# Moving the transposes of two normalized tiles from TensorE to DMA, between the input loads

## The edit

`NP` goes from 10 to 8. TensorE, VectorE and ScalarE take tiles 8 and 9 out of the TensorE path by their loops over `NP`. SyncE issues the DMA transpose of tile 8 just ahead of the load of x tile 12, and that of tile 9 just ahead of the load of x tile 14; each first waits for ScalarE to have normalized the tile, and the loads behind it in program order wait with it.

```diff
-    NP = 10
+    NP = 8
...
                 e.wait_ge(d_wvb[5], 16)
+            if q == 12:
+                s_norm_transpose(e, 8)
+            if q == 14:
+                s_norm_transpose(e, 9)
             e.dma_start(out=x_t[:, q, :], in_=x_h[q * 128:(q + 1) * 128, :]).then_inc(d_x[q], 16)
-        for q in range(NP, NT):
+        for q in range(NP + 2, NT):
             s_norm_transpose(e, q)
```

## What the kernel has to compute

```python
def attn(x, W):                       # x is a layer-normed input
    kv = x @ W.T
    K, V = kv[..., :d], kv[..., d:]
    scores = einsum('bqd,bkd->bqk', x, K) + causal_mask
    return x + einsum('bqk,bkd->bqd', softmax(scores), V)

def ffn(x, rail_maker, rail_up_proj, w_cproj):
    xr = x.reshape(b, t, 64, 16)
    y = einsum('btri,hrij->bthrj', xr, rail_maker)
    z = einsum('bthrj,hrkj->bthrk', y, rail_up_proj)
    return gelu(z.reshape(b, t, -1)) @ w_cproj.T

x = x + attn(layernorm(x), W)
x = x + ffn(layernorm(x), rail_maker, rail_up_proj, w_cproj)
```

## The kernel as it stood

| | |
|---|---|
| time, median of 3 runs | 1089.7 us |
| time of the profiled execution | 1088.92 us |
| its span, slowest core (core 0) | 1087.4 us |
| spans of the eight cores | 1085.4 to 1087.4 us |
| busy: PE / DVE / ACT / POOL | 1077.1 / 790.3 / 454.4 / 465.3 us |
| granted TensorE clock | 0.999 to 1.000 of full speed |
| DMA moved | 68.00 MB, mean 63 GB/s |

### Profiler output for the unedited kernel

How to read it: one execution, slowest core, us unless ns; L and a number is a source line. 1 busy time by engine, 2 the same in 40 slices (tenths; PEclk the granted TensorE clock), 3 DMA queues, 4 the chain that set the end, 5 groups by cost and what they waited for, 6 DMA issues and landing times.

```text
span 1087.4 us, 17862 instructions; the slowest of 8 cores (1085.4 to 1087.4 us)
## 1 busy us (share of the span) xinstructions
PE 1077.1 (99%) x5444; PEld 473.6 (44%) x5444; DVE 790.3 (73%) x1256; ACT 454.4 (42%) x536; POOL 465.3 (43%) x528
## 2 busy tenths in 40 slices
PE   8999999999999999999999999999999999999998
PEld 5444444444444444444444444444444444444443
DVE  4840365549778887878777878787887778887786
ACT  3634322133444444444444444444444444444442
POOL 5350122247626161626263534344353626162654
PEclk9999999999999999999999999999999999999999
DMA  9794043575250505050413233141505050505034
GB/s 184 224 122 73 13 60 67 88 114 96 41 78 2 78 1 79 1 78 5 75 18 61 33 46 46 33 57 23 76 3 78 1 78 1 79 1 78 1 136 174
DMA packets 71480, 68.00 MB, mean 63 GB/s; under 512 B 44512, under 2 KB 48608, under 8 KB 71136
## 3 DMA queue, kind: packets, MB, share of 16 engines
q0 software_dynamic: 23328, 39.86, 25.1%
q1 hardware_dynamic: 47776, 26.48, 10.1%
q10 hardware_dynamic: 288, 0.52, 0.1%
HBM read 88.08 MB, written 8.39 MB: 89 GB/s over the span
## 4 chain that ended last, share of the span: by engine, by line
PE 96%; DMA 2%; POOL 1%; DVE 1%; issue 0%; ACT 0%; DVEq 0%; ACTq 0%; SPq 0%; POOLq 0%
PE PS L615 72%; PE PS L583 5%; PE PS L554 5%; PE PS L530 5%; PE PS L607 4%; PE PS L517 3%; DMA wv_bf<-wvT 2%; DMA x_t<-x 1%; POOL wv_bf L246 0%; PE PS L537 0%; PE PS L569 0%; PE PS L504 0%; POOL wv_bf L249 0%; DVE vt L848 0%; DVE bnst L829 0%
## 5 line engine op out<-in xcount | busy, mean ns | idle before, releaser
L788 DVE TENSOR_TENSOR x_t<-PS,x_t 128x512 f32<-128x512 f32 x640 | 438.7, 686 | 165.5 <-PE PS L615 163.2
L997 ACT ACTIVATE h<-PS 128x2048 bf16<-128x2048 f32 x128 | 240.3, 1877 | 194.9 <-PE PS L607 194.9
L615 PE MATMUL PS<-T,h 128*128 128x512 bf16 x1024 | 263.5, 380 | 0.0
L351 POOL TENSOR_TENSOR T<-wlo 128x512 bf16<-128x512 bf16 x64 | 71.9, 1151 | 295.7 <-DVE S L822 295.7
L351 POOL TENSOR_TENSOR T<-whi,T 128x512 bf16<-128x512 bf16 x124 | 143.8, 1190 | 57.7 <-DVE S L822 55.5
L969 ACT COPY x_t<-PS 128x512 f32<-128x512 f32 x128 | 74.6, 583 | 184.5 <-PE PS L615 184.5
L615 PEld LDWEIGHTS PS<-T,h 128*128 128x128 bf16 x1024 | 95.1, 98 | 120.2 <-issue 14.0
L615 PE MATMUL PS<-whi,h 128*128 128x512 bf16 x512 | 132.1, 380 | 0.0
L615 PE MATMUL PS<-whi,S 128*128 128x512 bf16 x512 | 131.3, 379 | 0.2
L615 PE MATMUL PS<-wlo,S 128*128 128x512 bf16 x512 | 131.4, 379 | 0.0
L615 PE MATMUL PS<-wlo,h 128*128 128x512 bf16 x512 | 131.4, 379 | 0.0
(11 more groups left out here) (91 smaller groups left out, 932.5 us busy)
## 6 DMA issues: line engine op xcount, KB each, us to landing
wlo<-wcT POOLq DMA_DIRECT2D x64, 256.0 KB, 7.5
whi<-wcT POOLq DMA_DIRECT2D x64, 256.0 KB, 12.2
x_t<-x SPq DMA_DIRECT2D x16, 512.0 KB, 8.3
y<-x_t SPq DMA_DIRECT2D x30, 256.0 KB, 2.3
wv_bf<-wvT POOLq DMA_DIRECT2D x16, 128.0 KB, 14.9
wk_bf<-wkT POOLq DMA_DIRECT2D x16, 128.0 KB, 4.9
abA<-abp POOLq DMA_DIRECT2D x1, 1024.0 KB, 11.6
abB<-abp POOLq DMA_DIRECT2D x1, 1024.0 KB, 16.8
```

The source lines that it names most:

```text
L351: i = e.tensor_tensor(out=out[:, z, :], in0=a[:, z, :], in1=b[:, z, :], op=ALU.subtract)
L615: i = e.matmul(bank(bk), A[:, z, j * 128:(j + 1) * 128], B[:, z, :], start=(first and z == 0), stop=(z == 3), skip_group_check=True)
L788: e.tensor_tensor(out=acc, in0=bank(bk), in1=acc, op=ALU.add).then_inc(v_cpe, 1)
L997: e.activation(out=h[Bk % 2][:, R % 2, :, :, :].rearrange("p z s t -> p z (s t)"), in_=bank(bk, 4).rearrange("p (z k) -> p z k", k=512), f ...
```

## Timing with the edit

Run time stayed within half a per cent, up by 0.28%.

The kernel became slower: 1092.8 us (median of 22 executions) against 1089.6 us for the kernel before, run beside it. The ratio is 1.0028, 95% interval 1.0022 to 1.0035, that is about 3.1 us (0.0028 x 1089.6). The prediction was 1088.9 us in a range of 1088.2 to 1091.0. Medians are over all executions; ratios, ranges of times and counts over cores leave out executions in which some cores ran at a lowered clock throughout, and of the one trace taken in such an execution, that with the loads on GpSimd's queue, only the four undisturbed cores are used.

What follows compares the result with a forecast made beforehand. The prediction took TensorE to bound the kernel where the change acts: 1089.7 - 0.86 = 1088.84 us, with a fraction perhaps lost in a short wait for tile 8. It predicted 1088.9 us, range 1088.2 to 1091.0.

Steps and rivals of the forecast that it cites:

- TensorE saves 0.43 us for each tile, and all of it lies on the path.: Value matmuls on TensorE: dropping 16 identity transposes for tiles 8 and 9 gains 0.43 us each, 0.86 us in all.
- Tile 8 lands at 3.1 to 5.8 us, mostly hidden.: Tile 8's DMA transpose: ready at 43.03 us, landed at 46.1 to 48.8, wanted by TensorE at about 48.3.
- Tile 9 lands at 3.1 to 5.8 us too, ahead of need.: Tile 9's DMA transpose: ready at 45.39 us, landed at 48.5 to 51.2, wanted by TensorE at 51.8.
- Only two loads are queued, so they land at the short end, near 5.3 us.: Late x loads: short end of 5.3 to 13.2 us expected; VectorE reads tile 12 6.9 us after its new issue.
- If it ends slower, loads and transposes hold each other up, tile 12's load comes late, TensorE waits for tile 12, 1092.5 us.: On the one queue: tile 12 lands 6.3 us late, TensorE waits 3.7 us; slower by over 0.2% had chance 0.14.
- the slack: Tile 12: about 2.6 us between its transpose's landing near 59.3 us and TensorE's need near 61.9.

## Looking back

### Why the prediction was wrong

The main cause of the slowdown: the loads of x tiles 12 to 15, 2 MB, were issued from 42 to 46 us on (by core), where before they had all landed by 45.1 to 47.7 us; and in this stretch TensorE now also needs tiles 9 and 10 from DMA transposes. The transposes meet the loads, with the DMA engines 88% busy and more on core 4, and tile 9 landed 5.9 to 10.7 us after its issue, where a transpose that met idle DMA engines had taken 3.1. TensorE, which had waited for no transpose before, waited 0.7 to 4.6 us on every core. With the two transposes kept on DMA and all x loads issued early again, the time was back at 1.0004 of the kernel before (0.9995 to 1.0014); with the loads late and the two transposes back on TensorE it was 0.9997 (0.9988 to 1.0006). It takes both.

Point by point:

- *TensorE saves 0.43 us for each tile, and all of it lies on the path.* Right, in the stretch itself. On core 1 the kernel before took from 39.59 to 75.01 us, 35.42 us, from the start of tile 6's values to the first key matmul. With both transposes on DMA and only x tiles 14 and 15 loaded late, the same core, which waited for nothing, took 39.53 to 74.06, 34.53 us: 0.89 us less, forecast 0.86. Four of the other cores in that run, which waited for no transpose either, took 34.53 to 34.55 us. It is 0.08% of the time, and no comparison of whole kernels shows it: that run's ratio is 0.9999 (0.9989 to 1.0009).
- *Tile 8 lands at 3.1 to 5.8 us, mostly hidden.* Right: 3.2 to 3.6 us, no wait.
- *Tile 9 lands at 3.1 to 5.8 us too, ahead of need.* This step failed. The landings behind it are of transposes with no x load in flight, and the longer ones among them already stood beside small loads (5.4 us beside two of 128 KB). The change itself puts two loads of 512 KB ahead of tile 9 and two behind it, and it took 5.9 to 10.7 us. The forecast had tile 9 ready 0.6 us before its need at the late end, so even a small delay was enough.
- *Only two loads are queued, so they land at the short end, near 5.3 us.* It held for the first load, the one that VectorE reads first: 4.0 to 5.7 us on seven cores, 8.1 on core 4. It failed for the rest: the last of the four took 7.1 to 11.4 us. The second pair joins the first, and both join the transposes. Even with tiles 8 and 9 left to TensorE the four took 3.5 to 8.3.
- *If it ends slower, loads and transposes hold each other up, tile 12's load comes late, TensorE waits for tile 12, 1092.5 us.* That loads and transposes hold each other up was right, and it had 0.14 of the chances. The path was wrong: the stop comes at tile 9 or 10, and no core waited for tile 12. So it is luck that 1092.5 is near the measured 1092.8. The sum has a slip as well: with tile 9 wanted at 51.8 us and 3.47 us for each tile, tile 12 is wanted at 62.2, not 61.9, which makes the slack 2.9 us and the time 1092.2. (Tiles 12 and 13 had been issued at 31.9 and 32.4 us, not near 34; nothing hangs on it.)
- *Not in the forecast: the slowest of eight cores, and the clock.* The typical core lost 1.6 us and the slowest 3.4. On core 4 the wait of 4.6 us was followed by more than 3 us at the 1.2 GHz level, 1.5 us more. The step between weight loads there is 0.42 to 0.43 us, against 0.217 from matmul to matmul at full clock. The Trainium skill, page "TensorE: Matmul & The Clock Gate", section "Wait — 56ns, not 53.3ns?", has 426.7 and 215.7 ns from start to start for 512 columns at the two levels; the trace agrees.

Is it the order in the queue, or what the queues share? Sharing is enough. With the same loads moved to another queue, ScalarE's or GpSimd's, the time got worse (ratios 1.0064 and 1.0090), though SyncE's queue then held only transposes after x tile 11. What being ahead in one queue is worth was not isolated: in the changed kernel tile 8 stood ahead of the loads and landed in 3.2 to 3.6 us, but these were also issued 1.4 us behind it, against 0 us with ScalarE's queue, where it took 7.2 to 12.9. The place ahead is no sure shelter: with tile 9 also put ahead of all four loads, it still took 4.9 to 6.3 us on four cores, and the wait moved on to tile 10 (2.0 to 3.7 us, ratio 1.0043). The Trainium skill, page "DMA: Bandwidth & Descriptors", section "Issuing engines are not separate DMA queues", says that DMAs from ScalarE, SyncE and GpSimd all run on the same 16 DMA engines and interleave there. The runs agree: another issuing engine bought no room.

Open: how much of a transpose's delay is bytes ahead of it and how much is the low rate while both kinds are in flight (104 to 217 GB/s on core 4 from 43 to 49 us) was not separated, nor whether the limit is the DMA engines or the memory behind them. Nor was the clock's share of the 3.1 us measured by itself; the 1.5 us are read from one core.

### What to carry to other kernels

A latency read from a DMA that met idle engines holds only while they stay idle; if the change itself moves loads into the same stretch, price the new DMA with the bytes that are then in flight. When a view gives a range of landings, look at what stood beside the long ones. Moving the loads to another engine's queue did not take them out of the way, and took from tile 8 the head start that it had; issuing them early did take them out of the way, and so did moving fewer bytes. Where the metric is the slowest of eight cores, a stall that varies from core to core counts with its worst case, and a long one costs TensorE's clock as well: here a gain of 0.86 us on every core could not stand against one core's 4.6 + 1.5 us.

### What was not expected of the hardware

- Four loads of 512 KB, issued two and two and with tiles 8 and 9 transposed by TensorE, took 3.5 to 8.3 us each to land.
- With the loads on another hardware queue nothing protected the transpose issued at the same moment: 12.9 us for one tile on core 0, where it takes 3.1 with the engines idle.
- TensorE's clock after stops of different lengths: 1.00 after 2.4 us (core 0 of the changed kernel), 0.50 after 4.6 us (core 4) and already 0.50 during a stop of 7.5 us (core 0, loads on ScalarE's queue). Stops of nearly the first length went the other way: after 2.47 us on core 3 with the loads on ScalarE's queue, and 2.72 us on core 6 with both transposes on DMA and all loads early, it fell to 0.50 within 1 us of the restart. The short stop cost as much clock as the long one. From tile 6's values to the first key matmul (by weight loads; 34.37 us where TensorE never waits) that core 6 took 38.94 us, 1.9 more than its stop explains; core 4 of the changed kernel took 40.80, 1.8 more; three cores that stopped for 2.1 to 2.2 us and kept their clock (both transposes ahead of the four loads) took 0.2 more.
